# The gates reach the odd partitions by a copy within SBUF

**Trace summary.** How to read it: one execution, slowest core, us unless ns; L and a number is a source line. 1 busy time by engine, 2 the same in 40 slices (tenths; PEclk the granted TensorE clock), 3 DMA queues, 4 the chain that set the end, 5 groups by cost and what they waited for, 6 DMA issues and landing times.

```text
span 403.0 us, 7618 instructions; the slowest of 8 cores (384.9 to 403.0 us)
## 1 busy us (share of the span) xinstructions
PE 357.8 (89%) x1231; PEld 217.6 (54%) x1231; DVE 283.8 (70%) x496; ACT 262.3 (65%) x431; POOL 172.3 (43%) x259
## 2 busy tenths in 40 slices
PE   5897999999899989799999979888998999867765
PEld 3454666665565656456556546445655566544342
DVE  3155898869669768669668759648859687866455
ACT  1455778786676867576767657664776777656633
POOL 2032245446355544454544534544354455555312
PEclk9999999999999999999999999998999999999969
DMA  7975758987989897798798797879987888778864
GB/s 172 311 250 212 243 189 293 321 263 266 325 269 302 313 308 236 295 309 253 278 308 259 275 287 237 313 206 318 309 259 247 288 262 238 216 259 237 236 234 156
DMA packets 39598, 106.31 MB, mean 264 GB/s; under 512 B 6272, under 2 KB 8448, under 8 KB 33152
## 3 DMA queue, kind: packets, MB, share of 16 engines
q1 hardware_dynamic: 39264, 105.30, 80.8%
q10 hardware_dynamic: 288, 0.52, 0.5%
HBM read 79.19 MB, written 26.62 MB: 263 GB/s over the span
## 4 chain that ended last, share of the span: by engine, by line
DMA 54%; PE 22%; issue 13%; DVE 5%; ACT 3%; DVEq 1%; SPq 1%; ACTq 0%
DMA gates<-gates_dram 40%; DMA gates_dram<-weight_T 12%; PE ps_tok L727 5%; PE ps_out L772 3%; PE ps_y L711 3%; PE ps_y L715 3%; PE ps_y L712 3%; DMA x_ring<-x 2%; PE ps_mix L772 2%; ACT ps_y L497 2%; DVE acc L638 1%; PE ps_logits L743 1%; DVE ps_y L638 1%; PE ps_logits L745 1%; DVE half L608 1%
## 5 line engine op out<-in xcount | busy, mean ns | idle before, releaser
L497 ACT ACTIVATE ps_y<-ps_y,shift 128x512 f32<-128x512 f32 x200 | 132.0, 661 | 50.8 <-PE ps_y L715 48.2
L711 PE MATMUL ps_y<-tok_hi,wT_hi 128*128 128x512 f32 x200 | 112.6, 563 | 35.0 <-DVE acc L638 30.4
L439 POOL TENSOR_TENSOR out_ring<-out_ring,x_ring 128x1024 f32<-128x1024 f32 x48 | 113.2, 2358 | 18.1 <-ACT out_ring L505 18.1
L638 DVE TENSOR_TENSOR acc<-ps_y,gates 128x1024 f32<-128x1024 f32 x50 | 61.1, 1221 | 74.9 <-DMA gates<-gates_dram 73.5
L727 PE MATMUL ps_tok<-x_ring,w1T 128*128 128x512 f32 x176 | 84.5, 603 | 2.0 <-DMA x_ring<-x 2.0
L711 PEld LDWEIGHTS ps_y<-tok_hi,wT_hi 128*128 128x128 f32 x200 | 38.1, 191 | 81.3 <-issue 79.6
L715 PE MATMUL ps_y<-tok_lo,wT_hi 128*128 128x512 f32 x200 | 79.7, 399 | 0.0
L712 PE MATMUL ps_y<-tok_hi,wT_lo 128*128 128x512 f32 x200 | 79.5, 398 | 0.0
L638 DVE TENSOR_TENSOR ps_y<-ps_y,gates 128x1024 f32<-128x1024 f32 x50 | 61.4, 1227 | 12.8 <-ACT ps_y L497 12.6
L727 PEld LDWEIGHTS ps_tok<-x_ring,w1T 128*128 128x128 f32 x176 | 33.6, 192 | 43.4 <-issue 43.3
L477 ACT ACTIVATE ps_tok<-ps_tok,shift 128x512 f32<-128x512 f32 x44 | 29.1, 662 | 42.7 <-PE ps_tok L727 42.6
(11 more groups left out here) (73 smaller groups left out, 318.8 us busy)
## 6 DMA issues: line engine op xcount, KB each, us to landing
gates<-gates_dram SPq DMA_DIRECT2D x50, 1024.0 KB, 9.8
x_ring<-x SPq DMA_DIRECT2D x48, 512.0 KB, 8.6
out<-out_ring SPq DMA_DIRECT2D x46, 512.0 KB, 8.0
out<-out_ring SPq DMA_DIRECT2D x8, 256.0 KB, 2.8
x_ring<-x SPq DMA_DIRECT2D x4, 256.0 KB, 8.4
gates_dram<-weight_T SPq DMA_DIRECT2D x25, 16.0 KB, 2.6
late_raw<-w_late ACTq DMA_DIRECT2D x1, 384.0 KB, 7.9
w_raw<-w ACTq DMA_DIRECT2D x1, 128.0 KB, 3.0
```

Source lines behind the costliest of these rows:

```text
L439: nc.gpsimd.tensor_tensor(out_ring[:, :, out_place(n)], out_ring[:, :, out_place(n)], x_ring[:, :, x_place(n)], ALU.add).then_inc(res_adde ...
L497: nc.scalar.activation(ps_y[:, e], ps_y[:, e], ACT.Silu, bias=shift[:, 1 + e:2 + e])\
L638: return nc.vector.tensor_tensor(where.rearrange("p e (b c) -> p e b c", c=BLOCK), ps_y[:, e:e + 2].rearrange("p e (b c) -> p e b c", c=BL ...
L711: nc.tensor.matmul(where, wT_hi[:, m0 + k], hi[k], start=(k == 0), stop=False)
```

**Old kernel.**

| what | value |
| --- | --- |
| time, median of 3 runs | 410.15 us (407.55 to 413.61) |
| the profiled execution's own time | 404.52 us |
| its span on the slowest core | 403.0 us (cores: 384.9 to 403.0) |
| PE, DVE, ACT, POOL busy | 89%, 70%, 65%, 43% |
| granted TensorE clock of the cores | 0.981 to 1.000 |
| HBM read, written by that core | 79.19 MB, 26.62 MB |
| DVE idle for the gates' landing | 73.5 us in 29 of 50 waits |
| PE idle for DVE's first product | 30.4 us in 18 waits |
| SyncE idle for `weight_T` | 201.6 us in 25 waits |
| chain that ended last: the gates' broadcast, their write | 40%, 12% of the span |

**Reference program.**

```python
x_in = bn_silu(einsum('bchw,oc->bohw', x, w1))          # 256 -> 128 channels
tokens = x_in.transpose(0, 2, 3, 1).reshape(-1, 128)
probs = softmax(tokens @ router_w.T + router_b)         # 4 experts
topw, topi = top_k(probs, 2); topw = topw / sum(topw)
wd = zeros((N, 4)).at[arange(N)[:, None], topi].set(topw)   # the gates
ye = silu(einsum('nc,eoc->neo', tokens, center) * inv + shift)
out_moe = einsum('neo,ne->no', ye, wd)
return bn_silu(einsum('bchw,oc->bohw', out_moe, w3)) + x    # 128 -> 256 channels
```

**Change tried.** The broadcast from DRAM goes to the 64 even partitions. When it has landed, a second DMA, also issued by SyncE, copies them within SBUF to the 64 odd partitions, and VectorE waits for that one. In SyncE's order the copy has a lead of 2.05 chunks, the broadcast 2.6221 as before.

```diff
-SP_ORDER = {"load": 13.7136, "gates_to_rows": 2.8502, "gates_to_all": 2.6221, "store": -3.1718}
+SP_ORDER = {"load": 13.7136, "gates_to_rows": 2.8502, "gates_to_even": 2.6221, "gates_to_odd": 2.05, "store": -3.1718}
...
+        gates_even_in = [sem(f"gates_even_in{n}") for n in range(GATE_SLOTS)]
...
-            def gates_to_all(n):
+            def gates_to_even(n):
                 sp.wait_ge(gates_out, 16 * (pair(n) + 1))
...
-                sp.dma_start(gates[:, n % GATE_SLOTS].rearrange("p b e c -> p (b e c)"),
-                             row.to_broadcast([P, E * CHUNK])).then_inc(gates_in[n % GATE_SLOTS], 16)
+                sp.dma_start(gates[0:P:2, n % GATE_SLOTS].rearrange("p b e c -> p (b e c)"),
+                             row.to_broadcast([P // 2, E * CHUNK])).then_inc(gates_even_in[n % GATE_SLOTS], 16)
+
+            def gates_to_odd(n):
+
+                sp.wait_ge(gates_even_in[n % GATE_SLOTS], 16 * (n // GATE_SLOTS + 1))
+                sp.dma_start(gates[1:P:2, n % GATE_SLOTS], gates[0:P:2, n % GATE_SLOTS])\
+                    .then_inc(gates_in[n % GATE_SLOTS], 16)
```

More of the change, by code:

```diff
@@ L344, in _ @@
             sp.dma_start(par[:, :], params).then_inc(params_in, 16)
-            ops = {"load": load, "gates_to_rows": gates_to_rows, "gates_to_all": gates_to_all, "store": store}
+            ops = {"load": load, "gates_to_rows": gates_to_rows, "gates_to_even": gates_to_even,
+                   "gates_to_odd": gates_to_odd, "store": store}
             for n in range(FIRST_LOADS):
                 load(n)
-            chunks = {"load": range(FIRST_LOADS, n_chunks), "gates_to_rows": pairs, "gates_to_all": every, "store": every}
+            chunks = {"load": range(FIRST_LOADS, n_chunks), "gates_to_rows": pairs, "gates_to_even": every,
+                      "gates_to_odd": every, "store": every}
             for name, n in program_order(SP_ORDER, chunks):
```

**After the run.** The changed kernel takes 461.85 us (median of 4 runs, 460.48 to 470.01), the kernel before 408.85 us in the same comparison. The ratio is 1.13, 95% interval 1.122 to 1.1381: 13% slower. In some executions the cores of one die run some per cent longer at a lower granted clock; the ratios and their intervals leave those out. The profiled execution took 460.48 us, with a span of 458.9 us on core 4.

What follows compares the result with a forecast made beforehand. Bound by the gates' loop through VectorE and DMA, 14.65 us a pair; with the change, write 3, first even half 5.2 and second 8.5 make 16.7 us, 2.05 more, 49 us in 24 pairs: 458 us predicted, range 426 to 492.

Steps and rivals of the forecast that it cites:

- The bound: Loop through the gates: VectorE turns weights, DMA writes them, broadcast returns them, VectorE multiplies, then turns the next; 14.65 us a pair.
- The bytes: DMA queue: a second limit close behind, 105.30 MB at 323 GB/s while busy; the change removes no bytes from it.
- The rival: Broadcast slow from 128 reads of one DRAM row: 1.3 us a pair saved, about 380 us; faster by over 2%: 0.04.
- The first gates of a pair: Gates' landing for VectorE: about 2 us later, as the even half saves 1.6 us and the odd costs 2.0 + 1.6.
- The base: Landing of the whole broadcast before the change, taken as 6.77 us; 1.6 us less gives the first even half.
- The order on SyncE: SyncE's issue order: odd copies wait for even halves, so two landings follow each other in every pair, 16.7 us.
- the predicted 16.7 us a pair: Time of a pair in the changed kernel, instead of 14.65 us: some 2.05 us more.
- the write: DMA write of a pair's weights to DRAM: about 3 us of the pair.
- the first even half: Landing of a pair's first broadcast to the even partitions: 6.77 - 1.6 = 5.2 us.
- the second: Landing of a pair's second even half, queued with odd copy, store and load (2.1 MB): about 8.5 us.
- The pace before: Time of a pair in the kernel before, read from weight turns at 196.73 and 211.38 us: 14.65 us.

**Why the prediction came out right, and where it missed.**

The main cause is that SyncE waits in its fixed order. All loads of x, stores of the output and gate transfers are issued by SyncE, one after the other. The change makes it wait for each even half before it may issue the copy, and everything behind, among it the next pair's write of the weights, waits too. Finished weights stood 0.18 us before their write was issued in the kernel before, and 2.79 us in the changed one (means of 24 pairs); the pace went from 14.26 to 16.76 us a pair. Adding only such a wait to the kernel before, with whole broadcasts and no copy, took it from 403.06 us to 463.72 us. Keeping the copy, but issuing the two even halves of a pair together so that mostly one landing holds SyncE up, took the changed kernel back to 418.68 us.

The Trainium skill, page "DMA: Bandwidth & Descriptors", section "Rules for kernel authors", says for a DMA that reads what an earlier one wrote: "Wait on the first DMA's completion semaphore before issuing the second". So the wait itself can't simply be left out; no run here copied without it. The trace shows how long it holds SyncE, whose queue carries nearly all traffic (105.30 of 106.32 MB): 239.5 us in 50 waits.

Point by point:

- The bound, a loop from the weights over write and broadcast to VectorE and back, was right. SyncE waited 201.6 us for the weights before, 8.4 us after: the new loop on SyncE overtook the old one.
- The bytes were judged rightly: 105.30 MB in the queue before and after. Fewer reads from DRAM (52.97 instead of 79.19 MB) bought no time against the kernel before. The rival, about 380 us, put the 9.8 us of a whole broadcast down to its 128 reads of one DRAM row, so that an even half of 4.9 us and a copy of 3.6 would be quicker together. Their landings came near that, 5.3 and 2.9 us (medians); the gain did not, as finished weights waited for SyncE. With SyncE mostly freed, and the broadcasts of a pair issued together in both, the kernel with copies was still the slower one, 418.68 against 397.52 us.
- The first gates of a pair were to land about 2 us later. This step failed. From the issue of the first broadcast to VectorE's product it took 8.77 us before and 8.44 after (means of 24 pairs). The new parts were sized well: 5.10 us until the copy is issued (5.2 forecast for the even half), 3.34 from there to the product (3.6 for the copy). The base was not: the landing of 6.77 us is that of one pair with a short one, 7.0 us to the product, where the pairs range from 6.1 to 11.1 us. A whole broadcast landed in 9.8 us (median) before, and in 6.9 us where SyncE was held after each one, so some 2.9 us of it went without any halving. That this part is time behind other transfers in the queue is likely, and not shown.
- The order on SyncE, with two landings one behind the other in every pair, was right, and is the cause. Of the predicted 16.7 us a pair the run shows 16.76. Its terms (means of 24 pairs) are 2.98 us for the write (3 predicted), 5.10 for the first even half (5.2), 8.01 for the second (8.5), and 0.68 for the last copy's issue (none). The second half has another make-up than forecast: 1.96 us in which SyncE issues a copy, a store and a load, then 6.05 us until the landing lets the next copy go, not one landing of 8.5 us behind 2.1 MB. Too much in this term and nothing for the copy's issue cancel; that the sum is so near is luck.
- The pace before was sized by one pair, 14.65 us; its mean was 14.26. So the loss is 2.50 us a pair and not 2.05, 60 us in 24 pairs instead of 49. At the two ends of the run 4.1 us come back, which the sum did not have. These errors lean against each other too, so it is in part luck that the forecast of 458 us is so near to the measured 461.85 us.

Still open is how the price of the copy divides where SyncE does not delay the weights. With the broadcasts of a pair side by side, the kernel with copies took 1.0104 times the kernel before and that without 0.9664, some 18 us apart. The stretch from the first broadcast's issue to VectorE's product is 9.15 us there with the copy and 7.80 without, so the rest lies on the gates' own path; the shares of the copy's landing and of the queue's other traffic in it are not divided. Copies issued by an engine other than SyncE, which would take the waits out of its order, were not tried.

**What to carry to other kernels.**

A wait of an issuing engine holds up everything behind it in its order: here finished weights stood 2.79 us a pair instead of 0.18. Before making one DMA depend on another, look for what the queue's engine waits for last: if finished work starts to wait for that engine, a landing that used to overlap has become serial. Issue the independent transfers of a stage first and the dependent ones behind them, so that one landing covers the other: here that one move brought the changed kernel from 1.13 times the time of the kernel before to 1.0104 times, of which 3.4 points are what it is worth without a copy.

**What the runs showed that was not expected.**

- In the same place of the same order, the odd half copied within SBUF landed in 2.9 us (median), the odd half read from DRAM in 4.7 us. The kernels took 1.13 and 1.2352 times the kernel before. The copy was the cheaper source there.
- Two half broadcasts instead of one whole cost 1.3% (416.72 against 411.37 us). By the Trainium skill, page "DMA: Bandwidth & Descriptors", section "Rules for kernel authors", two transfers to disjoint halves of the partitions serialize and aren't worth it. The run agrees that there is no gain; whether they serialize it does not show.
- A half transfer to or from every second partition held SyncE for 0.46 to 0.58 us at its issue (medians of four kernels), a whole one for 0.33 us in the kernel before. Size and partitions alone do not set this: where SyncE waited for each whole broadcast, the issue of a whole one took 0.62 us (median).
- Issuing the two whole broadcasts of a pair together, ahead of a store and a load, made the kernel before 3.4% faster (397.52 us), at 14.00 instead of 14.26 us a pair.
